# A depthwise convolution by Toeplitz matmuls: half of the images per PSUM bank, all columns of an image in one piece

**Profile.** One profiled execution on the slowest core, in us unless ns is written; L12 is line 12 of the kernel. 1 busy time (PEld: TensorE's weight loads), 2 busy tenths in 40 slices (PEclk: granted clock), 3 DMA queues, 4 the chain that ended last, 5 costly groups with the idle time before them and its releaser, 6 DMA issues. The chain is left out here.

```text
span 13780.3 us, 232173 instructions
## 1 busy us (share of the span) xinstructions
PE 13293.6 (96%) x75776; PEld 11022.1 (80%) x75776; DVE 11159.9 (81%) x14321; ACT 8256.3 (60%) x10990; POOL 4977.2 (36%) x4380
## 2 busy tenths in 40 slices
PE   6999989999999899999999999969999999999999
PEld 5999967777777677777777777759999999999999
DVE  5666656666666688888888888879999999999999
ACT  4777733333333577777777777735555555555555
POOL 1111122222222466666666666623333333333332
PEclk9999999999999999999999999989999999999999
DMA  5999888888887555555555555444444444544443
GB/s 157 256 255 257 243 264 262 261 261 260 261 261 254 143 141 140 142 139 142 141 140 138 140 139 139 116 116 126 127 129 114 127 126 127 129 115 127 126 127 90
DMA packets 1788987, 2327.31 MB, mean 169 GB/s; under 512 B 43522, under 2 KB 1544898, under 8 KB 1739074
## 3 DMA queue, kind: packets, MB, share of 16 engines
q1 hardware_dynamic: 1702658, 1839.83, 44.5%
q0 software_dynamic: 86016, 484.84, 15.9%
HBM read 1507.09 MB, written 817.40 MB: 169 GB/s over the span
## 5 line engine op out<-in xcount | busy, mean ns | idle before, releaser
L77 PE MATMUL e_ps<-e_xh,e_th 128*128 128x480 f32 (+7 forms) x8640 | 2947.7, 341 | 70.1 <-DVE e_xl L1459 69.7
L79 PE MATMUL e_ps<-e_xh,e_tl 128*128 128x480 f32 (+7 forms) x8640 | 2955.2, 342 | 0.0
L78 PE MATMUL e_ps<-e_xl,e_th 128*128 128x480 f32 (+7 forms) x8640 | 2948.3, 341 | 0.0
L1106 DVE TENSOR_REDUCE c_nmax<-c_ps_s 128x2 f32<-128x512 f32 x2048 | 1407.0, 687 | 764.5 <-PE c_ps_s L961 710.8
L1066 ACT ACTIVATE c_prob<-c_ps_s,c_nmax 128x256 f32<-128x256 f32 x4096 | 1717.6, 472 | 407.8 <-DVE c_nmax L1106 380.9
L1397 POOL TENSOR_TENSOR e_g<-e_t 128x3777 f32<-128x3777 f32 x192 | 1246.1, 6490 | 1433.4 <-DVE e_xl L1459 1410.4
L77 PEld LDWEIGHTS e_ps<-e_xh,e_th 128*128 128x128 f32 x8640 | 1621.7, 188 | 158.3 <-DVE e_xl L1459 73.9
L78 PEld LDWEIGHTS e_ps<-e_xl,e_th 128*128 128x128 f32 x8640 | 1623.9, 188 | 86.7
L79 PEld LDWEIGHTS e_ps<-e_xh,e_tl 128*128 128x128 f32 x8640 | 1622.4, 188 | 80.6
L1429 ACT ACTIVATE e_th<-e_g 128x1920 fp32r<-128x1920 f32 x384 | 1581.5, 4118 | 7.3 <-PE e_ps L79 3.7
L674 ACT ACTIVATE b_th<-b_t 128x384 fp32r<-128x384 f32 x576 | 522.7, 907 | 1716.5 <-PE b_ps L79 1675.0
(11 more groups left out here) (151 smaller groups left out, 27677.7 us busy)
## 6 DMA issues: line engine op xcount, KB each, us to landing
e_t<-kpad POOLq DMA_DIRECT2D x384, 944.8 KB, 10.6
b_t<-in_w POOLq DMA_DIRECT2D x1152, 96.0 KB, 5.8
q<-a_tok SPq DMA_DIRECT2D x32, 3072.0 KB, 17.0
k<-a_tok SPq DMA_DIRECT2D x64, 1536.0 KB, 10.1
v<-a_tok SPq DMA_DIRECT2D x32, 3072.0 KB, 20.0
b_raw_v<-v SPq DMA_DIRECT2D x24, 4096.0 KB, 29.3
b_raw_q<-q SPq DMA_DIRECT2D x24, 4096.0 KB, 17.6
b_raw_k<-k SPq DMA_DIRECT2D x24, 4096.0 KB, 31.8
```

The lines of the kernel that those rows point to most:

```text
L77: pe.matmul(out, w_hi, x_hi, start=start, stop=False)
L78: pe.matmul(out, w_hi, x_lo, start=False, stop=False)
L79: return pe.matmul(out, w_lo, x_hi, start=False, stop=stop)
L1106: dve.tensor_reduce(nmax[:, h, :], ps_s[:, h % 2, :].rearrange("p (b t) -> p b t", b=2), AX.X, ALU.max, negate=True).then_inc(maxed, 1)
```

**Old kernel.**

| | before |
|---|---|
| median of 3 runs | 13784.93 us (13774.96 to 13785.68) |
| the profiled execution: its own time, its span | 13782.02 us, 13780.3 us |
| TensorE (PE) busy | 13293.6 us, 96% of the span |
| weight loads (PEld) busy | 11022.1 us, 80% |
| VectorE (DVE) busy | 11159.9 us, 81% |
| ScalarE (ACT) busy | 8256.3 us, 60% |
| first and last depthwise matmul start | 1788.2 us, 4542.6 us |
| matmuls of the depthwise stage | 3 lines of 3456; 430, 431 and 432 ns mean |

**Task.**

```python
qk = conv2d(x, w_qk, b_qk, pad=0)
q, k = jnp.split(qk, 2, axis=1)
v = conv2d(x, w_v, b_v, pad=0)
cape = conv2d(v, w_cape, b_cape, pad=2, groups=DIM)
q = im2cswin(conv2d(q, w_q5, b_q5, pad=2, groups=DIM) + cape)
k = im2cswin(conv2d(k, w_k5, b_k5, pad=2, groups=DIM) + cape)
...                        # attention on q, k, v; + cape; then layer 1, a 55x55 depthwise convolution
```

**Change tried.** A PSUM bank held half of the columns (`h`) of all 32 images; now it holds all 32 columns of half of the images. A matmul's moving operand, 32 runs of 16 columns before, is 16 runs of 32. VectorE's view of the raw tile follows: for each `h` it was 32 images at a stride of 2 * C8 * WH = 256 elements with 16 columns each, and is now 16 images x 2 column halves, 32 pieces of 16 columns at a stride of C8 * WH = 128.

```diff
                 for h in range(2):
-                    at = lambda t: view(raw[t][:, :], (h * C8 + c) * WH, [[2 * C8 * WH, IMAGES], [1, WH]])
+
+                    at = lambda t: view(raw[t][:, :], h * IMAGES * C8 * WH + c * WH, [[C8 * WH, IMAGES], [1, WH]])
                     src = ps[:, p, h, :].rearrange("p (b w) -> p b w", w=WH)
...
                         for h in range(2):
-                            cols = slice(1 + h * WH - d, 1 + (h + 1) * WH - d)
+                            some, cols = slice(h * IMAGES // 2, (h + 1) * IMAGES // 2), slice(1 - d, 1 + WP - d)
                             last = matmul3(pe, ps[:, p, h, :], th[p][:, wt], tl[p][:, wt],
-                                           xh[p][:, :, cols], xl[p][:, :, cols], start=d == 0, stop=d == 1)
+                                           xh[p][:, some, cols], xl[p][:, some, cols], start=d == 0, stop=d == 1)
                     last.then_inc(prod, 1)
```

**Forecast.** The prediction took TensorE to bound the depthwise stage, the only part changed. 576 steps x 18 matmuls x 17 ns = 176 us, so 13785 - 176 = 13609 us, between 13430 and 13790.

**After the run.** The edit saved 1.5% of the run time.

| | before | after |
|---|---|---|
| median | 13785.31 us (13774.96 to 13786.19) | 13576.56 us (13564.17 to 13577.7) |
| ratio, 95% interval | | 0.9848, 0.9831 to 0.9865 |
| profiled execution: its time, its span | 13782.02, 13780.3 us | 13564.17, 13562.5 us |
| first to last depthwise matmul start | 2754.4 us | 2553.3 us |
| median step, start to start | 4.767 us | 4.387 us |

A forecast was written before the change was run, and what follows sets the result against it.

The forecast's parts named there:

- TensorE sets the pace of the stage: Depthwise stage: TensorE busy 498.97 of 500 us, VectorE 346.12, DMA share 0.81, to rise to about 0.87.
- The excess over the contiguous pace is paid per run, so half the runs give back half, 17 ns: Depthwise matmuls: 264 ns against 230 contiguous; the 34 ns, about 1 ns a run, would fall by 17 ns.
- the 17 ns of the sum: Predicted saving per depthwise matmul, multiplied by 576 steps x 18 matmuls to give 176 us.
- nothing moves: Rival: the 34 ns belong to any strided walk or to something else in the stage; 13785 us, 1 in 5.
- 16 runs of 32 hide all of the price: Rival: 32-column runs are long enough to hide all of it, 352 us; 13433 us, 1 in 10.
- Nothing else should catch it: Depthwise stage: no other engine would limit the gain; VectorE needs 3.3 us of a step, DMA share about 0.87.
- The forecast of 176 us: Predicted gain over the depthwise stage: 576 steps x 18 matmuls x 17 ns, the step falling to 4.45 us.
- The way to a slower kernel: Depthwise reads: unaligned runs of 32 read worse than those of 16, adding 17 ns; 13961 us, slower with 0.06.

**Why the prediction was right, and where its size came from.**

**Main cause.** The kernel gained 209 us (13785.31 to 13576.56) because a depthwise matmul's 512 moving columns are read in 16 runs instead of 32, and runs that do not begin on a multiple of 16 bytes cost TensorE time: its pace fell from 264.8 to 243.7 ns a matmul. With the matmul part of the change alone, and VectorE writing where it wrote before, the kernel took 13567.79 us; all of the gain is there. With each matmul's 512 columns read as one contiguous run the pace was 233.7 ns in the same stage, so that the price belongs to the broken walk and not to the stage. For one matmul in three, those of shift 0, the size of the price stays open (see below).

**TensorE sets the pace of the stage** was right: before it was busy 499 of 500 us there, after it 494 to 497, with VectorE at 371 to 376 and a DMA share of 0.85 to 0.87 (0.87 was forecast).

**"The excess over the contiguous pace is paid per run, so half the runs give back half, 17 ns"** was right in direction and wrong in two points. First, a run as such has hardly a price: in a kernel whose images stand 48 columns apart in the split tiles, 34 before, 32 runs of 16 took 234 to 238 ns when they began 0, 4, 8 or 12 columns past a multiple of 64 bytes from the tile's start, and 291 to 294 ns at all twelve other begins. The Trainium skill, SBUF — State Buffer, section "Door 1: The DMA port swizzle", gives SBUF lines of 16 bytes, with a penalty for each access that crosses to a new one. This case's trace agrees with the 16 bytes: begins four columns of 4 bytes apart are alike. The same section of the Trainium skill says that two accesses to a line are enough to hide the latency. The measurement differs: a run that begins 2 columns past a line, with two columns on its first line and two on its last, costs as much (293 to 294 ns) as begins of 1 and 3. Second, half the unaligned runs cost about a third and not half: in that kernel the price over the aligned pace fell from 58 ns (293 less 235) with 32 runs to 20 ns (255 less 235) with 16. The change shows about the same, 264.8 - 235 = 30 ns before and 243.7 - 235 = 9 ns after. So the mis-sized term is the 17 ns of the sum: it measured 21 ns. That it came this near is in part luck: the excess was taken too large (34 ns for 30) and the share given back too small (a half for seven tenths). The two rivals by which nothing moves, or 16 runs of 32 hide all of the price, fall with the same numbers.

**"Nothing else should catch it"** held for the steady step and missed the turns of VectorE's loop, one for every 48 steps. After the change VectorE stood still 2.58 us at one of them before it split the next step's matrix, and TensorE waited 1.75 us for it; what VectorE did in that time the profile does not show. These are rows of the kernel after, the timeline of VectorE and then that of TensorE:

```profile
2412.30 1.41 DVE L708 SCALAR_TENSOR_TENSOR b_raw_k<-b_ps,b_bias,b_raw_v 128x512 f32<-128x512 f32 x2 [1.07 <-PE b_ps L79]
2416.28 0.82 DVE L686 TENSOR_TENSOR b_tl<-b_t,b_th 128x384 fp32r<-128x384 f32 x1 [2.58 <-issue]
```

```profile
2416.14 0.41 PE L79 MATMUL b_ps<-b_xh,b_tl 128*128 128x512 f32 x1
2418.29 0.51 PE L77 MATMUL b_ps<-b_xh,b_th 128*128 128x512 f32 x1 [1.75 <-DVE b_xl L689]
...
2420.08 0.63 PE L77 MATMUL b_ps<-b_xh,b_th 128*128 128x512 f32 x1
2420.51 0.63 PE L78 MATMUL b_ps<-b_xl,b_th 128*128 128x512 f32 x1
```

From 1.4 us after that wait on the matmuls start 0.43 us apart for some 3 us, and the windows of the kernel after show the granted clock at 0.91 in these 20 us, a time at the lower of the two levels (1.2 GHz):

```profile
2404.00:2424.00 20.00, 18.25 (x69) 13.88 (x68) 12.80 (x16) 6.89 (x8) 4.13 (x8) 0.91 0.76 241
```

In the kernel before the same turn left TensorE idle for less:

```profile
2475.54 0.86 DVE L686 TENSOR_TENSOR b_tl<-b_t,b_th 128x384 fp32r<-128x384 f32 x1 [1.61 <-issue]
```

```profile
2477.58 0.53 PE L77 MATMUL b_ps<-b_xh,b_th 128*128 128x512 f32 x1 [0.43 <-DVE b_xl L689]
```

TensorE's waits at the ten turns sum to 4.9 us before and 18.6 us after, and a stretch at the lower clock follows four of the ten after and none before. Steps over 0.3 us longer than the median sum to 8.2 us of excess in the stage before and 28.2 us after. So the sum reads, 576 steps x (4.767 - 4.387) = 219 us, less 20 us at the turns, 199 us; the stage measured 201. The remaining 8 us between the medians are no more than executions differ by (the four of the kernel after lie 13.5 us apart): over the kernels run here, all alike up to the first matmul of the stage, that matmul began between 1781 and 1789 us. The forecast of 176 us was 33 too small: the larger fall of the pace made 43 us more and the turns took 20 back; the rest, 10 us, is these 8 and the 2 by which the stage fell further than the sum.

**The way to a slower kernel**, that unaligned runs of 32 read worse than runs of 16, is refuted: with images 48 columns apart an unaligned run of 32 costs 20 / 16 = 1.3 ns, one of 16 costs 58 / 32 = 1.8 ns.

**Open.** In the kernels before and after, the images stand 34 columns apart, so that at shift 0 the runs begin 1 and 3 columns past a line in turn, never on one. By the begins alone these matmuls should have taken 292 ns before and 255 after; they took 266 and 245. With 64 runs of 8 at the same distance of 34, too, shift 0, where every run is unaligned, took no longer (280 ns) than the shifts -1 and 1 (288.5 and 281 ns), where half of them are. So the begin alone does not set the price; that it hangs on where one run ends and the next begins is a guess, for no run here varied the distance by itself.

**What to carry to other kernels.**

Where TensorE sets the pace, compare the distance of matmul starts with that of a matmul of the same size on contiguous data: 264 ns here, against 230 ns for contiguous columns in the long convolution, told that the walk through the tile cost time. Then make the runs of the moving operand longer, or let them begin on multiples of 16 bytes; but look at every shift that is read, for with the old runs of 16 and images 48 instead of 34 columns apart shift 0 was freed (236 ns), both other shifts became dearer (292 ns) and the kernel slower (13855.86 us beside 13771.76). And count what the loop turns of the neighbouring engines leave of their slack, which shrinks with every step that gets shorter: TensorE's mean wait at a turn was 0.5 us with steps of 4.77 us, 1.9 us with 4.39 and 3.5 us with 4.21.

**What the runs showed of the hardware that had not been expected.**

- TensorE's moving operand in 4-byte columns: runs that begin and end on 16 bytes read at 232 to 238 ns per 512 columns, whether 16 or 32 of them; runs that begin elsewhere, 254 to 257 ns for 16 runs of 32 and 291 to 294 ns for 32 runs of 16, all with rows 48 columns apart. How far off made no difference.
- 64 runs of 8, with rows 34 apart, took 283.7 ns, less than 32 unaligned runs of 16 with rows 48 apart.
- VectorE's store from PSUM took 747 to 748 ns for pieces of 8 or 16 columns, at strides of 128 or 256 elements.
